# A Strassen-like linear layer with adapters: order of the first super-chunk's parts, U2's place, and the last bank in halves

### Which function is being tuned?

```python
base_out = jnp.einsum('bti,oi->bto', x, W) + b
A = lora_As[adapter_mapping]
Bm = lora_Bs[adapter_mapping]
lora_h = jnp.einsum('bti,bir->btr', x, A)
lora_out = jnp.einsum('btr,bro->bto', lora_h, Bm)
out = x + base_out + lora_out * SCALING      # SCALING = 2
```

### What does the change do?

In the first super-chunk four pieces of work stand at other places. On ScalarE the read of h's first bank (fh) stands ahead of T1's first high part, and hs_high and b_sign of the second chunk stand later. On VectorE T1's second low part stands ahead of C11's sums, and hs_low and split_b of the second chunk stand behind T3's and S3's parts. On TensorE, in both super-chunks, U2's low-rank product of four matmuls stands behind S3T3 instead of ahead of it. The last output bank is summed and stored in two halves of 256 tokens.

```diff
             # sync engine, behind all other stores
+            for tokens in (FIRST, SECOND):
+                sp.wait_ge(h_read, 12 * SUPERS + (1 if tokens == SECOND else 0))
+                first = (HALF - 1) * N + tokens.start
+                sp.dma_start(out[CHUNKS - 1, :, first:first + N // 2], fb[:, HALF - 1, tokens]
+                             ).then_inc(fb_stored[HALF - 1], 16)
...
             # ScalarE, first super-chunk
             high_w(S1T1, PAIRS[0])
+            fh(0, 0)
             act.wait_ge(t1_done, 1)
             high_x(0, S1T1, PAIRS[0])
             act.wait_ge(s1_done, 2)
             high_w(S1T1, PAIRS[1])
-            fh(0)
+            for j in range(1, HALF):
+                fh(0, j)
...
             high_w(S2T2, PAIRS[0])
-            hs_high(0, 1)
             act.wait_ge(t2_done, 2)
             high_x(0, S2T2, PAIRS[1])
             act.wait_ge(s2_done, 2)
             high_w(S2T2, PAIRS[1])
-            b_sign(0, 1)
+            hs_high(0, 1)
...
             high_w(S3T3, PAIRS[1])
+            b_sign(0, 1)
...
             # VectorE, first super-chunk
             low_w(S1T1, PAIRS[1])
+            low_x(0, S1T1, PAIRS[1])
             dve.wait_ge(bias_loaded, 16)
             c11(0)
-            low_x(0, S1T1, PAIRS[1])
             add_h(0, 1)
             for i in range(2):
                 make_t2(0, i)
                 make_s2(i)
-                if i == 1:
-                    hs_low(0, 1)
                 low_x(0, S2T2, PAIRS[i])
                 low_w(S2T2, PAIRS[i])
-            split_b(0, 1)
             for i in range(2):
                 make_t3(0, i)
                 make_s3(i)
                 low_x(0, S3T3, PAIRS[i])
                 low_w(S3T3, PAIRS[i])
+            hs_low(0, 1)
+            split_b(0, 1)
...
-            c12(SUPERS - 1)
+            for j in range(HALF - 1):
+                c12(SUPERS - 1, j)
+            for tokens in (FIRST, SECOND):
+                c12(SUPERS - 1, HALF - 1, tokens)
...
             # TensorE, each super-chunk
                 product(s, S2T2, g, every, free=(g_read, 16 * s), done=g_done)
+                product(s, S3T3, g, every, free=(g_read, 16 * s + 4), done=g_done)
                 low_rank_ready(s, 1)
                 for j in every:
                     low_rank(1, 1, j, h, h_done)
-                product(s, S3T3, g, every, free=(g_read, 16 * s + 4), done=g_done)
```

More of the change, by code:

```diff
@@ L40 @@
 PAIRS = (slice(0, 2), slice(2, 4))
+ALL, FIRST, SECOND = slice(0, N), slice(0, N // 2), slice(N // 2, N)
 def lora_linear_kernel(nc, x, idx, w, bias, lora_a, lora_b, out):
@@ L260, in _ @@
                     store(2 * s, HALF + j, fa[:, j, :], fa_stored[j])
-                for j in range(HALF):
+                for j in range(HALF if s + 1 < SUPERS else HALF - 1):
                     sp.wait_ge(h_read, 12 * s + 8 + j + 1)
@@ L268, in _ @@
                         load_x(s + 1, B22, k)
+            for tokens in (FIRST, SECOND):
[3 more added lines that the diff above has]
+                             ).then_inc(fb_stored[HALF - 1], 16)
             for j in range(HALF):
                 sp.wait_ge(fa_stored[j], SUPERS * 3 * 16)
-                sp.wait_ge(fb_stored[j], SUPERS * 16)
+                sp.wait_ge(fb_stored[j], SUPERS * 16 + (16 if j == HALF - 1 else 0))
         @block.gpsimd
@@ L366, in biased, with fh @@
                                      ).then_inc(g_read, 1)
[L368 to L373, removed]
+            def fh(s, j):
+                act.wait_ge(h_done, 12 * s + j + 1)
+                if s >= 1:
+                    act.wait_ge(fa_stored[j], s * 3 * 16)
+                nc.scalar.activation(fa[:, j, :], h[j][:], ACT.Copy).then_inc(h_read, 1)
             def f2(s):
@@ L460, in _ @@
                 hs_high(s, 0)
-                fh(s)
+                for j in range(HALF):
+                    fh(s, j)
                 for i in range(2):
@@ L605, in c22, with c12 @@
                     nc.vector.tensor_tensor(fa[:, j, :], h[j][:], fa[:, j, :], ALU.add).then_inc(h_read, 1)
[L607 to L611, removed]
+            def c12(s, j, tokens=ALL):
+                dve.wait_ge(h_done, 12 * s + 8 + j + 1)
+                dve.wait_ge(g_read, 16 * s + 4 + j + 1)
+                nc.vector.tensor_tensor(fb[:, j, tokens], h[j][:, tokens], fb[:, j, tokens], ALU.add
+                                        ).then_inc(h_read, 1)
             dve.wait_ge(off_diag_made, 1)
@@ L684, in _ @@
                     low_x(s, A12B21, k)
-                c12(s - 1)
+                for j in range(HALF):
+                    c12(s - 1, j)
                 split_b(s, 0)
```

### What does the profiler show before the change?

The page is one execution under the profiler, slowest core; times in us unless marked ns, Lnnn a source line. Parts: engine busy times, 40 slices in busy tenths (PEclk is TensorE's granted clock), DMA queues, the critical chain, the costliest instruction groups (busy, mean ns, idle before and its releaser), DMA issues.

```text
span 179.6 us, 2290 instructions
## 1 busy us (share of the span) xinstructions
PE 174.7 (97%) x852; PEld 137.8 (77%) x852; DVE 117.4 (65%) x151; ACT 73.2 (41%) x99; POOL 24.8 (14%) x28
## 2 busy tenths in 40 slices
PE   7999999999999999999999999999999999999992
PEld 5786786667886887888888778768788888888881
DVE  4777999999999999922381257099990275620023
ACT  3318529406529499252422021750520735326000
POOL 1074348284020000000003200000000000000000
PEclk9999999999999999999999999999999999999999
DMA  6899992462003060998068200015000000604106
GB/s 173 292 395 386 390 387 87 172 209 91 0 0 117 0 231 8 277 331 317 9 232 248 108 0 0 4 47 187 2 0 0 4 0 0 235 0 175 62 0 234
DMA packets 12779, 24.28 MB, mean 135 GB/s; under 512 B 1760, under 2 KB 1760, under 8 KB 12768
## 3 DMA queue, kind: packets, MB, share of 16 engines
q1 hardware_dynamic: 11808, 20.98, 33.4%
q0 software_dynamic: 960, 3.15, 5.0%
HBM read 15.74 MB, written 8.39 MB: 134 GB/s over the span
## 4 chain that ended last, share of the span: by engine, by line
PE 66%; DVE 19%; issue 5%; DMA 3%; ACT 3%; POOL 2%; SPq 1%; DVEq 0%; ACTq 0%
PE g L723 12%; PE g L719 12%; PE g L727 12%; PE h L719 8%; PE h L727 8%; PE h L723 8%; DVE x_lo L506 4%; DVE hq L583 3%; DMA w_raw<-w 3%; DVE w_lo L495 2%; PE h L732 2%; DVE w_raw L513 1%; DVE x_sb L547 1%; DVE fa L598 1%; DVE w_raw L518 1%
## 5 line engine op out<-in xcount | busy, mean ns | idle before, releaser
L332 ACT ACTIVATE x_hi<-x_sb 128x1024 fp32r<-128x1024 f32 (+1 forms) x32 | 30.3, 950 | 49.1 <-PE h L719 12.1
L506 DVE TENSOR_TENSOR x_lo<-x_sb,x_hi 128x1024 fp32r<-128x1024 f32 (+1 forms) x20 | 20.8, 1044 | 17.6 <-ACT x_hi L332 17.3
L719 PE MATMUL g<-x_hi,w_hi 128*128 128x512 f32 x96 | 31.5, 396 | 0.1
L727 PE MATMUL g<-x_hi,w_lo 128*128 128x512 f32 x96 | 30.6, 390 | 0.0
L506 DVE TENSOR_TENSOR x_over<-x_sb,x_hi 128x1024 fp32r<-128x1024 f32 x12 | 14.7, 1223 | 12.9 <-ACT x_hi L332 12.9
L719 PEld LDWEIGHTS g<-x_hi,w_hi 128*128 128x128 f32 x96 | 17.8, 188 | 5.6 <-issue 1.0
L723 PE MATMUL h<-x_lo,w_hi 128*128 128x512 f32 x64 | 20.8, 391 | 0.3 <-DVE x_lo L506 0.3
L719 PE MATMUL h<-x_hi,w_hi 128*128 128x512 f32 x64 | 21.0, 394 | 0.0
L727 PEld LDWEIGHTS g<-x_hi,w_lo 128*128 128x128 f32 x96 | 18.0, 188 | 3.8
L723 PE MATMUL g<-x_lo,w_hi 128*128 128x512 f32 x64 | 20.9, 392 | 0.0
L727 PE MATMUL h<-x_hi,w_lo 128*128 128x512 f32 x64 | 20.7, 390 | 0.0
(11 more groups left out here) (67 smaller groups left out, 239.3 us busy)
## 6 DMA issues: line engine op xcount, KB each, us to landing
x_sb<-x SPq DMA_DIRECT2D x32, 256.0 KB, 5.2
out<-fa SPq DMA_DIRECT2D x24, 256.0 KB, 2.2
w_raw<-w SPq DMA_DIRECT2D x16, 256.0 KB, 6.9
out<-fb SPq DMA_DIRECT2D x8, 256.0 KB, 2.0
a_raw<-lora_a,a_at POOLq DMA_INDIRECT x8, 3.5
b_raw<-lora_b,b_at POOLq DMA_INDIRECT x4, 6.2
idx_sb<-idx SPq DMA_DIRECT2D x1, 4.0 KB, 4.8
bias_sb<-bias SPq DMA_DIRECT2D x1, 4.0 KB, 10.6
```

The lines of the kernel that those rows point to most:

```text
L332: nc.scalar.activation(x_high(s, p, k), x_source(p, k), ACT.Copy).then_inc(x_hi_done[p], 1)
L506: nc.vector.tensor_tensor(x_low(s, p, k), x_source(p, k), x_high(s, p, k).bitcast(F32), ALU.subtract).then_inc(x_lo_done[p], 1)
L719: return nc.tensor.matmul(bank[j][:], w_high(p, k)[:, j * P:(j + 1) * P], x_high(s, p, k), start=start, stop=False, skip_group_check=p in ...
L727: return nc.tensor.matmul(bank[j][:], w_low(p, k)[:, j * P:(j + 1) * P], x_high(s, p, k), start=False, stop=(k == HALF - 1), skip_group_ch ...
```

### How fast was the old version?

| | |
|---|---|
| time, median of 3 runs | 180.79 us (180.6 to 181.11) |
| the profiled execution | 181.42 us, span 179.6 us |
| TensorE matmul | 174.7 us busy, 97% of the span, 852 instructions |
| VectorE | 117.4 us, 65% |
| ScalarE | 73.2 us, 41% |
| GpSimd | 24.8 us, 14% |

### What happened to the run time?

The edit hardly moved the run time (+0.39%).

The changed kernel takes 181.38 us (median of ten runs, 181.11 to 181.63), the kernel before beside it 180.62 us (ten runs, 180.27 to 181.46). The ratio is 1.0039, 95% interval 1.0024 to 1.0053: slower by 0.4%. The profiled execution of the changed kernel took 181.38 us with a span of 179.6 us. Its span equals the one of the profiled execution of before, but that execution, at 181.42 us, lies near the upper end of its kernel's runs, and the one of the changed kernel in the middle of its own.

A forecast was written before the change was run, and what follows sets the result against it. The prediction took TensorE, busy for 97% of the span, as the bound. It counted 0.9 us at S3T3, 0.15 us at S1T1 and 0.1 us at the last bank, in sum 1.15 us: 179.6 us, range 179.1 to 180.3.

The forecast's parts named there:

- the wait of S3T3: TensorE at 56.36 us: first three matmuls take 1.56 us against 0.84 us and begin 0.2 us late; some 0.9 us together.
- the forecast gain: Whole kernel: 1.15 us saved in sum, to about 179.6 us; faster was given 0.82.
- come some 2 us earlier: First super-chunk: with split_b and hs_low behind S3T3's parts, T3, S3 and f2 come some 2 us earlier.
- I count the full 0.9 us there: U2's product, moved behind S3T3, covers no wait but has none in front, so S3T3's full 0.9 us is saved.
- The 0.32 us that S1T1 waited for its low x part: TensorE at 38.04 us: this wait goes, but S2T2's first parts come hardly earlier, so only 0.15 us was counted.
- The last bank in halves: Tail: the last bank's 0.69 us sum is halved, its first store leaves earlier; an estimated 0.1 us saved.
- The rival named: S3T3 waits for f2 in both super-chunks, the added half store delays the end: about 181.5 us; slower was given 0.04.

### Why was the prediction wrong?

The prediction said 179.6 us, faster; the changed kernel takes 181.38 us against 180.62 us and is slower by 0.4%.

The main cause: the change doesn't take the wait of S3T3, TensorE's fifth product, away; it turns it into a wait of 1.1 us at A22T4, the product behind it, which every trace of this order shows. hs_low and split_b, two pieces for the adapter that take 2.1 us of VectorE, stand now ahead of T4's sums. From these ScalarE makes A22T4's high parts, and only behind them stands f3, its four reads of the banks that S3T3 has filled and A22T4 needs. From S2T2's end to A22T4's first high by low product TensorE took 13.62 to 13.64 us in each of four traces with this order, and 12.51 to 12.53 us in three in which T4's sums were put ahead of the two pieces or f3 ahead of the last two of A22T4's high parts; its own matmuls need 12.5 us. Those edits made the kernel 180.1 to 180.2 us, 0.4% faster than the kernel before. The trace of before showed the limit already. There f3's four reads, from 66.50 us on, only just ran ahead of A22T4, whose first three matmuls took 0.90 us; an A22T4 that starts 0.9 us earlier had to wait:

```profile
66.50 2.44 ACT L365 ACTIVATE fa<-g,bias_sb 128x512 f32<-128x512 f32 x4
67.99 0.90 PE L719 MATMUL g<-x_hi,w_a 128*128 128x512 f32 x3
```

This wait explains why the forecast gain is missing. That the kernel is slower by 0.4%, and not level, came with another of its moves, the read of h's first bank (fh) ahead of T1's first high part: with that read put back alone the changed kernel took 180.81 us beside 180.78 us of the kernel before (0.9998, interval 0.9978 to 1.0017), with it 1.0039 and, once more, 1.0042.

Point by point:

- The prediction said that T3's and S3's parts and f2, ScalarE's reads of S2T2's banks, come some 2 us earlier: right. f2 began at 53.37 us instead of 55.54 us, and S3T3's first three matmuls took 0.85 us instead of 1.56 us.
- It said that U2's product, moved from ahead of S3T3 to ahead of A22T4, covers no wait any more, but "has none in front of it either: I count the full 0.9 us there": this is the step that failed. The saved time was read at S3T3 and carried to the end, without following VectorE on to T4 and ScalarE on to f3; the wait at A22T4 was put at nothing, and it measured 1.1 us. What was taken from ahead of T3 was put ahead of T4, so f3 began at 66.58 us, against 66.50 us in the trace of before. Nor could an earlier VectorE help: S3T3's second high part stands behind f2, which follows TensorE, so T4 began 6.36 to 6.37 us after S3T3's first product in all four traces of this order.
- The size of the saved wait was read from one execution. The trace of before came from a run of 181.42 us, of a kernel whose median was 180.62 us. In a trace of the same order with only the last bank halved (180.46 us) S3T3 didn't wait at all, and the stretch took 12.50 us. So the old order paid nothing in one trace and 0.95 us in the other, by how early VectorE was, and the changed one paid 1.1 us in all. How often the kernel before pays, two traces can't tell; with the wait at A22T4 taken away the kernel gained 0.66 to 0.77 us on the kernel before's median, less than the 1.15 us that the prediction added up.
- The 0.32 us that S1T1 waited for its low x part went as forecast, but S2T2 began with a wait of 0.27 us in its place; the prediction had counted 0.15 us. From S1T1's products at 36.9 us to S2T2's end TensorE took 18.22 us instead of 18.40 us, close to that. The 0.32 us, too, came with one execution: in the trace of before that low part took 1.68 us, in every other trace 1.21 to 1.23 us, and with only the last bank halved S1T1 didn't wait.
- Not priced at all was fh's first bank ahead of T1's high part. It waits for TensorE's first low-rank product, and VectorE idled 0.45 us in the changed kernel (0.83 us in a second trace). Alone on the kernel before it cost 0.17% (interval 0.01% to 0.33%); taking it out of the changed kernel was worth 0.4%; with the wait at A22T4 gone its place made no difference. So its price hangs on what else waits; how is open. The three parts of the change, each alone on the kernel before (the halves; fh and T1's low part; U2, hs_low and split_b), measured 1.0008, 1.0015 and 1.0014, none clear of 1, so no split of the 0.4% is shown.
- The last bank in halves was counted with 0.1 us. Alone it measured 1.0008 (0.9986 to 1.0031): no visible effect.
- The rival named, S3T3 waiting for f2 in both super-chunks, didn't happen: 0.85 us for its first three in both. That its time, 181.5 us, was nearly measured is chance; the wait that came stood one product later, in the first super-chunk alone.

The Trainium skill, PSUM — Partial Sum Buffer, section "Engine vs sequencer instructions", states that the queues of ScalarE, VectorE and GpSimd are strictly first in, first out. The traces agree: f3 began at 66.58 us, behind A22T4's fourth part (from 65.62 us on, 1.05 us long), though the last matmul into S3T3's first bank had begun at 63.78 us.

### What carries over to other kernels?

When a piece is moved on an engine that is busy throughout, its time doesn't vanish; it lands ahead of the next piece that another engine waits for, so follow the chain to the next two or three hand-overs (here f2, then T4, then f3) before a saved wait is counted. Look also at what stands in the same queue ahead of the instruction that frees a bank: moving f3 ahead of two parts took the changed kernel from 0.4% slower than the kernel before to 0.4% faster. And set the profiled execution beside the median first: a wait that one trace shows may be absent in a usual run.

### What did the runs show of the hardware?

The same pieces of VectorE's work in the same order took different times between the same two points. From S1T1's first low part to T4 it was 61.44 - 28.99 = 32.45 us in the kernel before and 60.32 - 28.35 = 31.97 us in the one with only the last bank halved. One instruction makes 0.46 us of it: T1's second low part took 1.68 us from 36.30 us on, where it began while GpSimd's sum on b_raw ran (35.60 to 36.90 us), and 1.22 us from 35.64 us on, where it began ahead of that sum (36.12 us, there 1.90 us long instead of 1.30 us). No run moved GpSimd's sum, so that the two hold each other up is not shown.

VectorE's sums and parts of 128x1024 show 1.22 us each and mostly begin 1.13 to 1.14 us apart. Where a low part stands behind a sum it begins 1.21 to 1.28 us after it: in the changed kernel each such low part begins 0.03 to 0.11 us after the end of the high part that it reads (43.02 us behind 41.86 + 1.06 = 42.92 us, for one), so it waits for ScalarE there. The Trainium skill, Perfetto Trace Analysis, section "Optimizing Scalar/DVE Operations", says that the write-acknowledgement half of an instruction's data-access overhead overlaps with the next instruction. The trace agrees with an overlap, here of 1.22 - 1.14 = 0.08 us.

Early in the kernel TensorE's wait for the adapter's gathered rows (a_raw) ahead of S1T1 was 0.8 us in three traces, 0.6 and 0.2 us in two, and not seen in the other six, though GpSimd's program, which gathers them, is the same in all. In those five the second gather shows 1.94 to 1.95 us on GpSimd, in the other six 0.94 to 0.95 us. Four of the five have fh at its old place, and no kernel with this wait was traced twice; that it makes part of the spread between executions of one kernel is not shown.
